# A decoder block: scratch written in eight parts from ScalarE's queue, the convolution's lo pass ordered after the next pairs, two normalizations moved to ScalarE

## The diff under test

The scratch is written by eight transfers, issued from ScalarE's queue at steps 12, 20, ... 68, in place of one from SyncE's queue at step 3. GpSimd's lo pass of group g waits until the pairs of group g+1 are formed, and VectorE forms pairs three groups ahead. The two normalizations of the attention part become ScalarE activations with scale and bias; VectorE computes the bias (minus mean times reciprocal deviation) in a small operation per batch. The skip product stays on VectorE, one step later; in the last batch two of the schedule's entries change places.

```diff
+ROW_PARTS = 8
...
-    EPI_END = {..., 26: ("vT", 0), 27: ("sk", 0), 28: ("vT", 1), 29: ("sk", 1)}
+    EPI_END = {..., 26: ("vT", 0), 27: ("vT", 1), 28: ("sk", 0), 29: ("sk", 1)}
...
 def _(sp):
-                    if m == 3:
-                        sp.wait_ge(s_klo, 1)
-                        sp.dma_start(t_rows[:, :, 0:2 * T_PAD],
-                                     k_halves.rearrange("g h w -> g (h w)").unsqueeze(1).to_broadcast([XG, P, 2 * T_PAD])
-                                     ).then_inc(s_rows, 16)
...
 def _(act):
+                def write_rows(n):
+                    if n == 0:
+                        act.wait_ge(s_klo, 1)
+                    of = slice(n * XG // ROW_PARTS, (n + 1) * XG // ROW_PARTS)
+                    act.dma_start(t_rows[of, :, 0:2 * T_PAD],
+                                  k_halves[of].rearrange("g h w -> g (h w)").unsqueeze(1).to_broadcast(
+                                      [XG // ROW_PARTS, P, 2 * T_PAD])).then_inc(s_rows, 16)
...
+                def first_norm(b, t):
+                    if t == 0:
+                        act.wait_ge(s_shift, b + 1)
+                    if b:
+                        product(act, "xT", b - 1, t)
+                    nc.scalar.activation(xn[:, t, :], X[:, b * TT + t, :], ACT.Identity, bias=shift[:, t:t + 1],
+                                         scale=rstd[:, t:t + 1]).then_inc(s_xn, 1)
+
+                def second_norm(b, t):
+                    if t == 0:
+                        act.wait_ge(s_shift2, b + 1)
+                    if b:
+                        product(act, "vT", b - 1, t)
+                        act.wait_ge(s_vn, (b - 1) * TT + t + 1)
+                    nc.scalar.activation(xn2[:, t, :], X[:, b * TT + t, :], ACT.Identity, bias=shift2[:, t:t + 1],
+                                         scale=rstd2[:, t:t + 1]).then_inc(s_xn2, 1)
...
+                    for t, at in enumerate((-24, -23)):
+                        b = plan.batch(m, at)
+                        if b is not None:
+                            first_norm(b, t)
+                    for t in range(TT):
+                        for b in plan.after(m, "wo", 1, 3 + t):
+                            second_norm(b, t)
...
+                    if m % 8 == 4 and 0 <= m // 8 - 1 < ROW_PARTS:
+                        write_rows(m // 8 - 1)
...
 def _(dve):
-                    nc.vector.tensor_scalar(xn[:, t, :], tile_of(b, t), mv[:, t, 0:1], rstd[:, t:t + 1],
-                                            ALU.subtract, ALU.mult).then_inc(s_xn, 1)
+                def shifts(b, mv_, rstd_, shift_, waited, done):
+                    dve.wait_ge(waited, b + 1)
+                    nc.vector.scalar_tensor_tensor(out=shift_[:], in0=mv_[:, :, 0], scalar=-1.0, in1=rstd_[:],
+                                                   op0=ALU.mult, op1=ALU.mult).then_inc(done, 1)
...
-                    written(nc.vector.tensor_scalar(xn2[:, t, :], tile_of(b, t), mv2[:, t, 0:1], rstd2[:, t:t + 1],
-                                                    ALU.subtract, ALU.mult))
+                    dve.wait_ge(s_xn2, b * TT + t + 1)
...
 # convolution, gpsimd and vector
                         pool.wait_ge(s_kvhi, g + 1)
+                        pool.wait_ge(s_kv, min(g + 2, XG))
                         nc.gpsimd.tensor_tensor(kv_lo[:, g % KR], kv32[:, g % 2], kv_hi[:, g % KR],
                                                 ALU.subtract).then_inc(s_kvlo, 1)
...
                     pairs(0)
                     pairs(1)
+                    pairs(2)
                     for g in range(XG - 1):
-                        if g + 2 < XG:
-                            pairs(g + 2)
+                        if g + 3 < XG:
+                            pairs(g + 3)
                         if g:
                             sums(g - 1)
                         weigh(g)
```

More of the change, by code:

```diff
@@ L104 @@
            35: ("sk", 1), 36: ("vT", 1)}
-    EPI_END = {19: ("oT", 0), 20: ("wo", 0), 21: ("oT", 1), 22: ("wo", 1), 26: ("vT", 0), 27: ("sk", 0),
-               28: ("vT", 1), 29: ("sk", 1)}
+    EPI_END = {19: ("oT", 0), 20: ("wo", 0), 21: ("oT", 1), 22: ("wo", 1), 26: ("vT", 0), 27: ("vT", 1),
+               28: ("sk", 0), 29: ("sk", 1)}
     def __init__(self):
@@ L193, in attention @@
         rstd, rstd2 = (sb(f"rstd_{n}", [P, TT], F32) for n in (1, 2))
+        shift, shift2 = (sb(f"minus_mean_rstd_{n}", [P, TT], F32) for n in (1, 2))
         xn, xn2 = (sb(f"xn_{n}", [P, TT, D], F32) for n in (1, 2))
@@ L244, in attention @@
         s_rstd, s_rstd2 = sem("rstd_ready_1"), sem("rstd_ready_2")
+        s_shift, s_shift2 = sem("shift_ready_1"), sem("shift_ready_2")
+        s_xn2 = sem("normed_2")
         s_d = sem("vector_step")
@@ L582, in vT_copy @@
                     if b == B // 2 and t == 0:
-                        act.wait_ge(s_rows, 16)
+                        act.wait_ge(s_rows, 16 * ROW_PARTS)
                     nc.scalar.activation(vT[:, :, b, t * P:(t + 1) * P], chunks("vT", b, t), ACT.Copy,
                                          scale=KV_SCALE).then_inc(s_vT, 1)
+                def first_norm(b, t):
[13 more added lines that the diff above has]
+                                         scale=rstd2[:, t:t + 1]).then_inc(s_xn2, 1)
                 high = {"xT": xT_high, "qk": qk_high, "v": v_high, "oT": oT_high, "vT": vT_copy}
@@ L730, in attention_moments, with skip_product @@
                     return nc.vector.bn_stats(stats2[:, t, :], tile_of(b, t))
-                def second_norm(b, t):
-                    dve.wait_ge(s_rstd2, b + 1)
+                def skip_product(b, t):
                     if b:
                         product(dve, "sk", b - 1, t)
-                        product(dve, "vT", b - 1, t)
                     elif t == 0:
                         dve.wait_ge(s_small, 32)
-                    written(nc.vector.tensor_scalar(xn2[:, t, :], tile_of(b, t), mv2[:, t, 0:1], rstd2[:, t:t + 1],
-                                                    ALU.subtract, ALU.mult))
+                    dve.wait_ge(s_xn2, b * TT + t + 1)
                     if t == 0:
@@ L762, in norms @@
                     for t in range(TT):
-                        for b in plan.after(m, "wo", 1, 4 + t):
-                            second_norm(b, t)
+                        for b in plan.after(m, "wo", 1, 5 + t):
+                            skip_product(b, t)
                     b = plan.batch(m, -30)
@@ L773, in norms @@
                         variances(stats, mv, ve, s_var)
[L774 to L777, removed]
+                    b = plan.batch(m, -25)
+                    if b is not None:
+                        if b:
+                            dve.wait_ge(s_xn, b * TT)
+                        shifts(b, mv, rstd, shift, s_rstd, s_shift)
+                    for b in plan.after(m, "wo", 1, 3):
+                        if b:
+                            dve.wait_ge(s_xn2, b * TT)
+                        shifts(b, mv2, rstd2, shift2, s_rstd2, s_shift2)
                 low = {"xT": xT_low, "c": rotate, "qk": qk_low, "v": v_low, "oT": oT_low, "wo": add_attention, "sk": skip_term}
@@ L954, in _ @@
                 def _(sp):
-                    sp.wait_ge(s_rows, 16)
+                    sp.wait_ge(s_rows, 16 * ROW_PARTS)
                     for g in range(XG):
```

## The program it belongs to

```python
# x: (8, 256, 512) float32; ctx: (8, 256, 512); attention with 16 heads of 32
x = x + attn(layernorm(x), W_c, b_c, W_d, b_d, W_o, b_o)   # C = x W_c (128 wide, part rotated); q,k,v = C W_d
x = x + xattn(layernorm(x), k, bias, ctx, ctx, num_heads=8)
x = x + ffn(layernorm(x), packed 4-bit gate, up, down)      # 512 -> 4096 -> 512

# xattn: v is the normed x; H = 256 / 8 = 32 groups g, pairs of i and j in 0..7
kv = v[b, g, i, :] * ctx[b, g, j, :]
y  = causal_convolution(kv, k[g, :]) + kv * skip
out[b, g, j, :] = sum_i y[b, g, i, j, :] * ctx[b, g, i, :]
```

## Baseline

| what | value |
|---|---|
| median of three runs | 1742.17 us |
| profiled execution: time, span | 1740.31 us, 1738.4 us |
| busy over the span: TensorE, VectorE, ScalarE, GpSimd | 87%, 72%, 33%, 19% |
| 200 to 300 us (attention): TensorE, VectorE, ScalarE, GpSimd busy | 86.81, 93.20, 70.26, 62.49 us |
| 480 to 520 us (convolution): TensorE, VectorE, ScalarE, GpSimd busy | 31.98, 40.00, 9.45, 20.35 us |
| scratch write (toeplitz_rows), issue to landing | one of 10240 KB, 54.2 us |
| loads of transposed context (ScalarE's queue), issue to landing | four of 1024 KB, 6.4 us |
| first normalization on VectorE (L655), 60 to 405 us | 12 of 1035 ns |

### Its profile

One profiled execution on the slowest core, in us unless ns is written; L12 is line 12 of the kernel. 1 busy time (PEld: TensorE's weight loads), 2 busy tenths in 40 slices (PEclk: granted clock), 3 DMA queues, 4 the chain that ended last, 5 costly groups with the idle time before them and its releaser, 6 DMA issues.

```text
span 1738.4 us, 22782 instructions
## 1 busy us (share of the span) xinstructions
PE 1508.1 (87%) x8624; PEld 747.6 (43%) x8624; DVE 1255.2 (72%) x1785; ACT 577.5 (33%) x896; POOL 329.6 (19%) x209
## 2 busy tenths in 40 slices
PE   3237888867888876788999999999999999999998
PEld 2225666543333334343444444444444444444443
DVE  4338999857999999866758568478477487586544
ACT  2336777742222221333223223232233233232221
POOL 2225666654544541000000000000000000000000
PEclk9768999997999997899999999999999999999999
DMA  6773443304111110201101002002011011000001
GB/s 226 175 179 111 120 141 104 105 22 109 32 35 31 31 31 1 73 0 37 37 1 48 26 1 71 4 11 62 0 35 39 2 37 37 1 1 1 25 25 49
DMA packets 59976, 90.16 MB, mean 52 GB/s; under 512 B 4660, under 2 KB 37940, under 8 KB 59352
## 3 DMA queue, kind: packets, MB, share of 16 engines
q1 hardware_dynamic: 56816, 80.25, 16.3%
q10 hardware_dynamic: 3048, 8.41, 1.5%
HBM read 61.31 MB, written 27.26 MB: 51 GB/s over the span
## 4 chain that ended last, share of the span: by engine, by line
PE 53%; DVE 5%; ACT 1%; issue 0%; DVEq 0%; ACTq 0%
PE ff_p_gate L1267 18%; PE ff_p_down L1283 17%; PE ff_p_up L1267 17%; DVE ff_w_lo L1166 1%; DVE ff_hidden L1394 0%; DVE ff_gated L1391 0%; DVE weights L854 0%; DVE ctx_transposed L1370 0%; DVE ff_tanh_arg L1386 0%; DVE ff_hidden_lo L1399 0%; ACT ff_hidden_hi L1340 0%; ACT ff_tanh L1337 0%; DVE sign_bits L843 0%; DVE ff_stats L882 0%; DVE ff_cubic L1385 0%
## 5 line engine op out<-in xcount | busy, mean ns | idle before, releaser
L1267 PE MATMUL ff_p_gate<-ctx_transposed,norm_t 128*128 128x512 f16 x1024 | 308.8, 383 | 9.0 <-DVE ff_w_lo L1166 5.4
L1267 PE MATMUL ff_p_up<-ctx_transposed,norm_t 128*128 128x512 f16 x1024 | 305.1, 380 | 0.2 <-DVE ff_hidden L1394 0.2
L979 PE MATMUL p_conv<-pairs_hi,toeplitz_halves 128*128 128x512 f16 x640 | 197.0, 382 | 54.3 <-issue 42.0
L1283 PE MATMUL ff_p_down<-norm_t,ff_hidden_hi 128*128 128x512 f16 x512 | 194.7, 380 | 3.2 <-DVE residual L1364 3.0
L1267 PE MATMUL ff_p_gate<-ctx_transposed,ff_w_lo 128*128 128x512 f16 x512 | 196.4, 384 | 0.0
L1283 PE MATMUL ff_p_down<-ff_w_lo,ff_hidden_hi 128*128 128x512 f16 x512 | 194.8, 380 | 0.0
L1283 PE MATMUL ff_p_down<-norm_t,ff_hidden_lo 128*128 128x512 f16 x512 | 194.7, 380 | 0.0
L1267 PE MATMUL ff_p_up<-ctx_transposed,ff_w_lo 128*128 128x512 f16 x512 | 194.0, 379 | 0.0
L1332 ACT ACTIVATE ff_cubic<-ff_p_gate 128x512 f32<-128x512 f32 x128 | 76.3, 596 | 349.0 <-PE ff_p_gate L1267 349.0
L1385 DVE TENSOR_SCALAR ff_cubic<-ff_cubic 128x512 f32<-128x512 f32 x128 | 54.5, 426 | 184.8 <-ACT ff_cubic L1332 184.3
L343 POOL TENSOR_TENSOR p_lo<-p,p_hi 128x512 f16<-128x512 f32 x128 | 152.9, 1199 | 164.2 <-ACT p_hi L572 163.8
(11 more groups left out here) (145 smaller groups left out, 2480.7 us busy)
## 6 DMA issues: line engine op xcount, KB each, us to landing
qk_rows<-qk SPq DMA_DIRECT2D x96, 128.0 KB, 2.0
qk_stacked<-qk_rows SPq DMA_DIRECT2D x64, 192.0 KB, 2.7
codes<-packed SPq DMA_DIRECT2D x16, 768.0 KB
code_scales<-scales SPq DMA_DIRECT2D x16, 768.0 KB
toeplitz_rows<-norm_t SPq DMA_DIRECT2D x1, 10240.0 KB, 54.2
toeplitz_halves<-toeplitz_rows SPq DMA_DIRECT2D x32, 256.0 KB, 3.1
ctx_natural<-ctx_natural_in ACTq DMA_DIRECT2D x8, 512.0 KB, 3.7
ctx_transposed<-ctx_t ACTq DMA_DIRECT2D x4, 1024.0 KB, 6.4
```

The costliest lines, as they stand in the source:

```text
L979: last = nc.tensor.matmul(pY[r][:, c * PAIRS:(c + 1) * PAIRS], toe[:, g % TR, half, cols], v_[:, g % KR, pairs_of], start=(n == 0), stop=( ...
L1267: last = nc.tensor.matmul(bank[:], w[:, r, hc // 2, third, e, cols], x_[:, q, e, tokens], start=(m == 0), stop=(m == 11))
L1283: last = nc.tensor.matmul(pD[t][:], h_[:, k % 2, tile], w[:, r, hc // 2, 2, hc % 2, :], start=(hc == 0 and m == 0), stop=(hc == HC - 1 and ...
```

## Expected

It took one TensorE wait behind the scratch write, then VectorE with TensorE close behind, to bound the attention part, and never-idle VectorE the convolution: 1742 - 40 (scratch) - 12 (normalizations) - 42 (convolution) = 1648 us, range 1618 to 1688.

## Measured

The kernel now needs 13.8% more time.

The changed kernel takes 1982.28 us (median of four runs, 1980.72 to 1983.91) against 1741.82 us before: a ratio of 1.1382, 95% interval 1.1362 to 1.1401, 240.5 us slower.

What follows compares the result with a forecast made beforehand.

Steps and rivals of the forecast that it cites:

- each part still fills the DMA engines for about 7 us: Attention part: each of the eight scratch parts on ScalarE's queue was to occupy the DMA engines for about 7 us.
- I give back 10 us: Attention part: 10 us deducted for waits behind the eight parts' own transfers, sized from five other waits summing to 7.3 us.
- the scratch would bring 40 us net: Attention part: removing TensorE's single 50.1 us wait behind the scratch write, less 10 us given back, gains 40 us.
- 12 us from the two normalizations: Attention part: moving 32 normalizations from VectorE, the fullest engine at 93%, to ScalarE gains 12 us of about 27.
- the 600 ns forecast: Attention part: ScalarE, 70% busy, was to take each moved normalization at some 0.6 us.
- The forecast's 27 us: Attention part: VectorE relief from 32 normalizations of about 1 us leaving and 16 small shift operations coming in; 12 us counted.
- 42 us from the convolution: Convolution: with the lo pass under sums and weighting, a group falls from 8.11 to 6.6 to 6.8 us; 31 groups at 1.35 us.
- The rival, that the sums would be held under the lo pass: Convolution: sums held like the pair product, a group 10.8 us, kernel near 1772 us; chance of slower 0.05.

## Afterwards

### Why the prediction was wrong

The main cause: the scratch was cut by groups, and four neighbouring groups are read from four neighbouring SBUF partitions, which together give only 24.9 GB/s. A part of an eighth of the bytes therefore takes as long (52.7 us on average) as the whole write did before (52.5 us), the eight parts take 421 us in place of 53, and the small transfers of the heads take turns with them row by row, so that TensorE waited 328.5 us for the row maxima in place of 57.4 us. The kernel took 1982.28 us, where 1648 us had been forecast and 1741.82 us were measured before. With only the choice of groups changed, to four that lie eight partitions apart, on the same four DMA engines, a part took 15 us and the kernel 1699.25 us in place of 1982.28 us. The places in DRAM changed with the groups, and no run changed those alone; but a store of 1024 KB to one stretch of DRAM landed after 4.3 us in the changed kernel, which speaks against DRAM as the cause.

- Step that failed: "each part still fills the DMA engines for about 7 us". It divided the old write's 54.2 us by eight and took the engines as the limit, whatever is read. A part took 52.7 us, and the profile's DMA share inside it is 22.3%, where the whole write from the same queue reached 95.8%. Cut by copies, so that each part reads all 32 partitions, a part took 5.6 to 7.3 us as forecast, and the kernel 1678.24 us.
- Two pages bear on that step. The Trainium skill, "DMA: Bandwidth & Descriptors", section "Why a DMA increments its semaphore by 16 and not by 1", says that a transfer is split over the largest number of engines, up to 16, that divides the slowest dimension of both sides. The trace agrees: 22.3%, 45.6% and 91.6% of the engines with 4, 8 and 16 groups. But that rule alone would make a part of 16 groups as fast as one of 32, and it moved half as much.
- The Trainium skill, "SBUF — State Buffer", section "Door 1: The DMA port swizzle (why `[64,N]` ≈ `[32,N]`)", says that DMA bandwidth goes by how many of 16 ports the partitions reach, and that four neighbouring partitions share one. It gives about 27 GB/s for partitions 0 to 3, which lie on one port, and about 218 GB/s for 0 to 31 on eight. The runs agree in the size: 24.9, 49.2, 98.1 and 197.0 GB/s with 4, 8, 16 and 32 neighbouring partitions.
- Step that was mis-sized in any case: "I give back 10 us" for the parts' own transfers, so that the scratch would bring 40 us net. Against the old write (1695.81 us with the rest of the change), the cut by copies brings 17.6 us (1678.24 us): TensorE still waits 38.1 us in all for the row maxima. Seven of these waits, 31.7 us, each end 9 to 13 us after the issue of a part; that the part causes them is read from this order. The forecast took the price from five waits of before, 7.3 us, that stood beside four loads of 1 MB; here eight parts of 1.3 MB come on top of those loads, at about 4.5 us for each of the seven.
- Step that failed: 12 us from the two normalizations, because VectorE was the fullest engine. With the old write put back the convolution began at 399.9 us against 399.4 us, so they brought nothing. VectorE lost 28.0 us of work, but got 11.0 us of shift operations and 3.5 us of longer skip products, and it waited 12.6 us more for the values' high half, which ScalarE writes later (its normalizations take 800 ns each, not the 600 ns forecast). The forecast's 27 us leave about 5 us of the 32 us for 16 shift operations. They took 784 ns each, on two columns, since 13 of the 14 between 60 and 400 us were held until a GpSimd lo pass had ended; the one that met none took 160 ns. That is the hold which the same forecast had found for the pair product, and had not applied to its own new operations. That the added wait is where the rest went is read from the trace, and whether VectorE was the limit there at all stays open: no run changed the normalizations alone.
- Step that was right: 42 us from the convolution. A group takes 6.66 us (forecast 6.6 to 6.8) in place of 8.11, the pair product 2.28 us in place of 3.86, and the stage 45.1 us less. The rival, that the sums would be held under the lo pass, did not come: they take 2.28 us under it. The kernel with the old write and the rest of the change, 46.4 us faster than before, is close to this term alone.
- The same page of the Trainium skill, "SBUF — State Buffer", section "SBUF: two separate sides", under "Reading the diagram", says that a VectorE operation with two SBUF inputs and a GpSimd operation that reads SBUF exclude each other for whole instructions. Both traces agree: the pair product ran on for 2.15 us behind a lo pass, and takes 2.28 us with none.

The range (1618 to 1688 us) would have held with the scratch cut by copies (1678.24 us) or moved whole to ScalarE's queue (1683.09 us, one run). That would have been partly luck, since the scratch brings 17.6 us at best in place of 40, and the normalizations nothing in place of 12. The rival named for slower, sums held under the lo pass with 1772 us, rested on the wrong stage. Not told apart: what limits a part of four groups that lie apart (a row 108 ns, 15 us a part) against the 6.8 us of one that reads all 32. An estimate from the transfer records: no row of the scratch in any run is shorter than 100 ns, and 128 rows of 107 ns on each of four engines are 13.7 us, so there the number of engines is the likelier limit.

### What to carry to other kernels

Before cutting a transfer into parts, look at what one part still reads and writes, not only at its bytes: here a part that was read from four neighbouring partitions took as long as the whole, and the same cut along the copies, which keeps all source partitions in each part, took an eighth. A DMA share far under the whole while a large transfer runs is the line to look for, and a share near the whole with half the bytes says that something other than the engines binds. A large write moved to another queue no longer stands before the small transfers in their queue, but it still takes turns with them on the engines, so its length counts more than its queue: moved whole to the other queue, and later, it gained 12.7 us here (one run), and in the eight slow parts it lost 286.5 us. And a hold that is found for one operation has to be looked for in the new ones as well, however small they are.

### What the runs showed of the hardware that had not been expected

- 16 DMA engines can be 91.6% busy and move 98.1 GB/s, half of the 197 GB/s they move at 95.8% with rows from 32 partitions: a row of 2560 bytes holds an engine for 374 ns or 185 ns on average by where it is read from, and for 108 ns when four engines read four partitions that lie apart.
- A write of 128 KB pieces beside such a part landed 41.2 us after its issue in place of 3.0 us, though 576 of its 768 rows ran within 2 us of their issue. It waits for the other 192 rows, which run while small and large rows alternate (90 and 94 in 10 us).
- ScalarE stood for 37.9 us at issuing transfers on the queue that held the scratch, up to 13.5 us at once, before it went on with its own work.
- An operation of VectorE on 128 x 2 elements with two SBUF sources took 784 ns on average in the attention part, with 13 of 14 ending 14 to 21 ns behind a GpSimd pass, and 160 ns where no pass ran. The reciprocal of 128 x 8 elements from PSUM took 195 ns there.
